# Linear attention in a decoder kernel: heads dealt over four strips of rows

**Trace summary.** The page is one execution under the profiler, slowest core; times in us unless marked ns, Lnnn a source line. Parts: engine busy times, 40 slices in busy tenths (PEclk is TensorE's granted clock), DMA queues, the critical chain, the costliest instruction groups (busy, mean ns, idle before and its releaser), DMA issues. The chain is left out here.

```text
span 2600.9 us, 37476 instructions
## 1 busy us (share of the span) xinstructions
PE 2227.2 (86%) x12648; PEld 1618.7 (62%) x12648; DVE 1417.5 (55%) x4103; ACT 1053.6 (41%) x2653; POOL 699.6 (27%) x673
## 2 busy tenths in 40 slices
PE   7995399978869959996699799687899799899898
PEld 5773277755547748884378666354465587465687
DVE  3565022246658957757133567544777443777455
ACT  3443011126525620045034166343567543567532
POOL 1012411110004424411634200264444200434111
PEclk9997699979969979997899899899999899999899
DMA  9114211067000010030254401400000000000000
GB/s 228 49 62 167 90 43 51 17 143 70 1 7 1 1 43 1 19 134 1 94 149 128 134 18 25 156 18 25 9 1 1 1 1 1 1 1 1 21 25 21
DMA packets 112236, 127.29 MB, mean 49 GB/s; under 512 B 46516, under 2 KB 100022, under 8 KB 110257
## 3 DMA queue, kind: packets, MB, share of 16 engines
q1 hardware_dynamic: 103312, 103.91, 15.0%
q0 software_dynamic: 8736, 20.99, 2.2%
HBM read 79.93 MB, written 47.90 MB: 49 GB/s over the span
## 5 line engine op out<-in xcount | busy, mean ns | idle before, releaser
L461 PE MATMUL bank<-weights,work 128*128 128x256 f32 (+5 forms) x1768 | 454.0, 394 | 18.8 <-DVE weights L2542 8.1
L461 PE MATMUL bank<-work,weights 128*128 128x256 f32 (+2 forms) x1552 | 393.4, 405 | 19.3 <-DVE work L4784 12.1
L461 PEld LDWEIGHTS bank<-weights,work 128*128 128x128 f32 (+2 forms) x1768 | 319.8, 192 | 101.6 <-issue 49.5
L461 PEld LDWEIGHTS bank<-work,weights 128*128 128x128 f32 x1552 | 293.9, 194 | 90.9 <-DVE work L4784 16.2
L845 POOL TENSOR_TENSOR work<-work,minus_half 128x2 f32<-128x2 f32 x96 | 69.5, 724 | 831.3 <-DVE work L838 831.3
L461 PE MATMUL bank<-weights,x_feat 128*128 128x512 f32 (+2 forms) x576 | 211.2, 500 | 14.8 <-ACT weights L4388 9.1
L870 ACT COPY x_feat<-bank 128x512 f32<-128x512 f32 x80 | 46.6, 585 | 300.8 <-PE bank L862 300.8
L461 PEld LDWEIGHTS bank<-weights,x_feat 128*128 128x128 f32 x576 | 106.0, 196 | 72.5 <-issue 48.3
L4412 ACT ACTIVATE work<-work 128x128 f32<-128x128 f32 (+1 forms) x256 | 137.2, 545 | 0.2
L1775 DVE TENSOR_TENSOR work<-bank,work 128x384 f32<-128x384 f32 (+1 forms) x64 | 31.4, 491 | 189.7 <-ACT work L1693 189.7
L461 PE MATMUL bank<-x_feat,weights 128*128 128x256 f32 (+3 forms) x400 | 117.2, 470 | 20.2 <-PEq L247 15.5
(11 more groups left out here) (460 smaller groups left out, 4549.7 us busy)
## 6 DMA issues: line engine op xcount, KB each, us to landing
weights<-in_weights SPq DMA_DIRECT2D x1, 12296.0 KB
weights<-in_weights SPq DMA_DIRECT2D x1, 9360.0 KB
weights<-in_weights SPq DMA_DIRECT2D x1, 8488.0 KB
work<-rows_in SPq DMA_DIRECT2D x62, 129.0 KB
rows_in<-ident SPq DMA_DIRECT2D x2, 3968.0 KB, 43.5
weights<-rows_back SPq DMA_DIRECT2D x8, 768.0 KB, 5.3
work<-rows_in SPq DMA_DIRECT2D x8, 645.0 KB, 4.2
rows_in<-ident SPq DMA_DIRECT2D x2, 2560.0 KB, 33.7
```

Source lines behind the costliest of these rows:

```text
L461: ins = nc.tensor.matmul(out, lhsT, rhs, start=(i == 0), stop=(i == len(pairs) - 1))
```

**Starting point.**

| | us |
|---|---|
| median of 3 runs | 2607.65 (2602.79 to 2610.49) |
| the profiled execution | 2602.64, span 2600.9, mean granted clock 0.927 |
| TensorE matmul busy | 2227.2 (86%) |
| VectorE busy | 1417.5 (55%) |
| ScalarE busy | 1053.6 (41%) |
| GpSimd busy | 699.6 (27%) |

**Computes.**

```python
q = silu(x @ Wq.T + bq).reshape(B, L, H, d).transpose(0, 2, 1, 3)   # B, H, L, d = 8, 16, 256, 16
k = silu(x @ Wk.T + bk).reshape(B, L, H, d).transpose(0, 2, 1, 3)
v = (x @ Wv.T + bv).reshape(B, L, H, d).transpose(0, 2, 1, 3)
# over chunks of 128 tokens:
kv_chunk = einsum('bhncd,bhnce->bhnde', kc, vc); S = cumsum(kv_chunk, axis=2) - kv_chunk
k_sum = kc.sum(axis=3);                          z = cumsum(k_sum, axis=2) - k_sum
scores = where(tril, einsum('bhnid,bhnjd->bhnij', qc, kc), 0)
num = einsum('bhnij,bhnje->bhnie', scores, vc) + einsum('bhnid,bhnde->bhnie', qc, S)
den = einsum('bhnid,bhnid->bhni', qc, cumsum(kc, axis=3)) + einsum('bhnid,bhnd->bhni', qc, z)
out = num / maximum(den, 1e-3)
x = layernorm(x + out @ Wo.T + bo)
```

**Change tried.** A unit now takes every second head of eight (heads 8m + s, 8m + 2 + s, 8m + 4 + s and 8m + 6 + s), so that its four heads lie on the four strips of 32 rows. Each head has a bank of its own, with 384 columns: the first 128 keys against all 256 queries, and the second 128 keys against the last 128. The mask is a tile of 384 columns with ones in its middle third. VectorE multiplies banks 0 and 1 with it. ScalarE copies banks 2 and 3 plain, and GpSimd then clears the masked elements of the two blocks of each in SBUF. The products wait for VectorE and for GpSimd. The normalised output is written to the unit's heads by a stride of two. One new semaphore, S.masked, shares the storage of an old one. The rest of the diff:

```diff
@@ -876,7 +876,7 @@
     return t // every if t >= 0 and t % every == 0 and t // every < count else None
 
 
-def heads_out(nc, K, A, weight, X, Z, least=None):
+def heads_out(nc, K, A, weight, X, Z, least=None, heads_of=lambda n: slice(4 * n, 4 * n + 4)):
 
     S = K.S
     c = Names()
@@ -949,7 +949,7 @@
             sums = den[:, u % 2, :, :]
         nc.vector.reciprocal(inverse[:, u % 2, :, :], sums).then_inc(S.sums_done, 1)
         v.wait_ge(S.sums_done, u + 1)
-        nc.vector.tensor_tensor(o[:, b % 2, :, 4 * n:4 * n + 4, :], turned[:, :, :, 0:HD],
+        nc.vector.tensor_tensor(o[:, b % 2, :, heads_of(n), :], turned[:, :, :, 0:HD],
                                 inverse[:, u % 2, :, :].unsqueeze(3).broadcast_to([P, 2, 4, HD]), ALU.mult
                                 ).then_inc(S.out_stored, 1)
 
@@ -979,15 +979,17 @@
     UNITS = B * QUADS
     BACK = LEAD + 3
     STEPS = QUADS * (B - 1) + BACK + 8
-    SEEN, AHEAD, X, Y, Z = (0, 1), (2, 3), (4, 5), 6, 7
+    X, Y, Z = (4, 5), 6, 7
     above = K.weights[:, words(0):words(0) + 9 * 1024]
     kT = above[:, 0:1024].rearrange("p (b k t) -> p b k t", b=2, k=KT)
     qz = above[:, 1024:3072].rearrange("p (b s k t) -> p b s k t", b=2, s=2, k=KT)
     vh = above[:, 3072:5120].rearrange("p (b i h c) -> p b i h c", b=2, i=2, h=H)
-    sT = above[:, 5120:9216].rearrange("p (u r i s t) -> p u r i s t", u=2, r=2, i=2, s=2)
-    seen, parity, hidden_bias = A(P), A(2), A(2, KT)
+    sT = above[:, 5120:8192].rearrange("p (u j t) -> p u j t", u=2, j=4)
+    seen = above[:, 8192:8576]
+    parity, hidden_bias = A(2), A(2, KT)
     zeros = A(D)
-    c = heads_out(nc, K, A, W["wo"], X, Z, least=1e-3)
+    c = heads_out(nc, K, A, W["wo"], X, Z, least=1e-3,
+                  heads_of=lambda n: slice(8 * (n // 2) + n % 2, 8 * (n // 2) + 8, 2))
 
     def sync(sp):
         follow_weights(sp, K, 0)
@@ -1008,12 +1010,23 @@
         nc.gpsimd.memset(seen, 1.0).then_inc(S.pool_step, 1)
         nc.gpsimd.memset(vh, 0.0).then_inc(S.pool_step, 1)
         p.wait_ge(S.pool_step, 2)
-        nc.gpsimd.affine_select(out=seen, in_=seen, compare_op=ALU.is_ge, fill=0.0, base=0, pattern=[[1, P]],
-                                channel_multiplier=-1)
+        for at in (0, 2 * P):
+            nc.gpsimd.affine_select(out=seen[:, at:at + P], in_=seen[:, at:at + P], compare_op=ALU.is_ge, fill=0.0, base=0,
+                                    pattern=[[1, P]], channel_multiplier=-1)
         nc.gpsimd.memset(vh[:, :, :, :, HD:HD + 1], 1.0).then_inc(S.pool_step, 1)
+        def mask_late(u):
+            p.wait_ge(S.pair1_stored, u + 1)
+            for j in range(2, 4):
+                own = sT[:, u % 2, j, :].rearrange("p (c t) -> p c t", c=3)[:, 0:3:2, :]
+                ins = nc.gpsimd.affine_select(out=own, in_=own, compare_op=ALU.is_ge, fill=0.0, base=0,
+                                              pattern=[[0, 2], [1, P]], channel_multiplier=-1)
+            ins.then_inc(S.masked, 1)
+
         weights_are_in(p, K, 0)
         p.wait_ge(K.inputs_loaded, 32)
         for t in range(STEPS):
+            if (u := at_step(t - LEAD, 1, UNITS)) is not None:
+                mask_late(u)
             if (b := at_step(t - BACK - 5, QUADS, B)) is not None:
                 c.power(p, b)
             if (b := at_step(t, QUADS, B)) is not None:
@@ -1048,26 +1061,26 @@
             if u:
                 pe.wait_ge(S.pair0_stored, u)
                 pe.wait_ge(S.pair1_stored, u)
-            for banks, at, tile, q in ((SEEN, 0, 0, 0), (AHEAD, 0, 0, 1), (SEEN, 2 * P, 1, 1)):
-                for r in range(2):
-                    rows = slice(32 * (2 * (n % 2) + r), 32 * (2 * (n % 2) + r) + 32)
-                    ins = nc.tensor.matmul(K.bank[banks[r]][:, at:at + 2 * P].rearrange("p (s t) -> p s t", s=2),
-                                           kT[rows, b % 2, n // 2, tile * P:(tile + 1) * P],
-                                           qz[rows, b % 2, :, n // 2, q * P:(q + 1) * P], start=True, stop=True)
+            m, s = divmod(n, 2)
+            for tile, at in ((0, 0), (1, L)):
+                for j in range(4):
+                    rows = slice(32 * j, 32 * j + 32)
+                    ins = nc.tensor.matmul(K.bank[j][:, at:at + L - tile * P], kT[rows, b % 2, m, tile * P:(tile + 1) * P],
+                                           qz[rows, b % 2, s, m, tile * P:L], start=True, stop=True)
             ins.then_inc(S.scores_done, 1)
 
         def products(u):
             b, n = divmod(u, QUADS)
             pe.wait_ge(S.pair0_stored, u + 1)
-            pe.wait_ge(S.pair1_stored, u + 1)
+            pe.wait_ge(S.masked, u + 1)
             if n == 0:
                 pe.wait_ge(S.v_stored, b + 1)
             c.free(pe, u)
-            for tile, at in ((0, 0), (1, P)):
+            m, s = divmod(n, 2)
+            for tile, at in ((0, 0), (1, L)):
                 for j in range(4):
-                    ins = nc.tensor.matmul(c.out_rows(u, j)[:, at:L], vh[:, b % 2, tile, 4 * n + j, :],
-                                           sT[:, u % 2, j // 2, tile, j % 2, 0:L - at],
-                                           start=tile == 0, stop=tile == 1)
+                    ins = nc.tensor.matmul(c.out_rows(u, j)[:, tile * P:L], vh[:, b % 2, tile, 8 * m + 2 * j + s, :],
+                                           sT[:, u % 2, j, at:at + L - tile * P], start=tile == 0, stop=tile == 1)
             ins.then_inc(S.out_done, 1)
 
         weights_are_in(pe, K, 0)
@@ -1112,20 +1125,19 @@
                                            bias=W["bk"][:, 0, m:m + 1])
             ins.then_inc(S.k_stored, 1)
 
-        def store_ahead(u):
+        def store_late(u):
             a.wait_ge(S.scores_done, u + 1)
             if u >= 2:
                 a.wait_ge(S.out_done, u - 1)
-            for r in range(2):
-                ins = nc.scalar.copy(sT[:, u % 2, r, 0, :, P:L],
-                                     K.bank[AHEAD[r]][:, 0:2 * P].rearrange("p (s t) -> p s t", s=2))
+            for j in range(2, 4):
+                ins = nc.scalar.copy(sT[:, u % 2, j, :], K.bank[j][:, 0:3 * P])
             ins.then_inc(S.pair1_stored, 1)
 
         weights_are_in(a, K, 0)
         a.wait_ge(S.gate_done, 1)
         for t in range(STEPS):
             if (u := at_step(t - LEAD, 1, UNITS)) is not None:
-                store_ahead(u)
+                store_late(u)
             if (b := at_step(t, QUADS, B)) is not None:
                 store_q(b)
             if (b := at_step(t - 1, QUADS, B)) is not None:
@@ -1154,10 +1166,8 @@
             v.wait_ge(S.scores_done, u + 1)
             if u >= 2:
                 v.wait_ge(S.out_done, u - 1)
-            for r in range(2):
-                ins = nc.vector.tensor_tensor(
-                    sT[:, u % 2, r, :, :, 0:P], K.bank[SEEN[r]][:, :].rearrange("p (k s t) -> p k s t", k=2, s=2),
-                    seen.rearrange("p (k s t) -> p k s t", k=1, s=1).broadcast_to([P, 2, 2, P]), ALU.mult)
+            for j in range(2):
+                ins = nc.vector.tensor_tensor(sT[:, u % 2, j, :], K.bank[j][:, 0:3 * P], seen, ALU.mult)
             ins.then_inc(S.pair0_stored, 1)
 
         weights_are_in(v, K, 0)
```

More of the change, by code:

```diff
@@ L160, in signals_of_odd_turns @@
     S.row_loaded_0 = S.sq_stored = sem("odd_row_loaded_0_or_sq_stored")
-    S.row_loaded_1 = sem("odd_row_loaded_1")
+    S.row_loaded_1 = S.masked = sem("odd_row_loaded_1_or_masked")
     S.row_loaded_2 = sem("odd_row_loaded_2")
```

**Forecast.** The prediction took TensorE to bound the first sublayer; a unit's scores falling from 1.56 to about 1.04 us would save about 16.5 us over 32 units, with the added work off the path, giving 2591 us, range 2584 to 2600.

**After the run.** Run time went down by 0.57%.

The changed kernel takes 2589.24 us (median of 4 runs, 2587.53 to 2594.83); the kernel before took 2606.18 us beside it. The ratio is 0.9943, with a 95% interval of 0.9928 to 0.9957, so about 14.9 us are gained (0.0057 x 2606, with an interval of 11.2 to 18.8); the two medians lie 16.9 us apart. The forecast was 2591 us, with a range of 2584 to 2600.

A forecast was written before the change was run, and what follows sets the result against it.

The forecast's parts named there:

- TensorE sets the pace, so its time comes off the whole: First sublayer, 80 to 100 us: TensorE busy 20.00 of 20.00 us, so time saved there shortens the whole unless a new wait intervenes.
- A unit's scores fall from 1.56 to about 1.04 us, 16.5 us over 32 units: First sublayer's score matmuls: eight products on four strips, 0.60 us plus 0.44 us a unit, saving about 16.5 us.
- GpSimd's and ScalarE's added work lies off the path: Score copies and selects: they end about 2.2 us after the scores, with some 4 us in hand before their products.
- The strongest way to the other side: Scores and products: weight loads don't overlap, GpSimd costs 0.8 us a unit, 0.3 us saved; 2624 us; chance of slower 0.03.

**Why the prediction was right.**

**The cause.** The gain is the score matmuls of four heads running side by side on four strips of rows. With the deal of heads put back alone, so that a unit's four heads lay on two strips, and with the bank a head, the narrower stores and GpSimd's clearing all kept, the kernel took 2608.1 us against 2606.2 us before any change; with four strips it took 2589.2 us. The same sixteen instructions held up the next matmul for 1.61 us on two strips and for 0.86 us on four, and a batch of four units took 18.99 us and 16.30 us (18.52 us before any change). The Trainium skill ("TensorE: Matmul & The Clock Gate", Part 3, "Measured speedup vs the span model") gives 3.07 times the speed for four row tiles of 512 columns; no run here packs four against one, but from two to four the runs show 1.61 / 0.86 = 1.87.

**TensorE sets the pace, so its time comes off the whole: right.** It was busy for 20.00 of 20.00 us before the change and for 19.75 after, both at a granted clock of 1.00, the 2.4 GHz level. In this stretch the saving was not eaten by the clock.

**A unit's scores fall from 1.56 to about 1.04 us, 16.5 us over 32 units: right in kind, and too small a saving.** They fell to 0.94 us. The forecast added 0.60 us for the eight instructions of 256 columns, by a rate of 0.075 us borrowed from another stage's scores on four strips, and 0.44 us for the eight of 128, an estimate of 0.055 us each. Both were a little high. In the changed kernel a unit's four rounds start at 83.188, 83.508, 83.723 and 83.833 us and the next matmul at 84.053: 0.32 + 0.215 = 0.54 us go to the columns of 256, and 0.11 + 0.22 = 0.33 us to those of 128. The groups' busy time (23.7 / 256 = 0.093 us and 13.3 / 256 = 0.052 us an instruction) hides this, since the two groups overlap. What the next matmul sees is 1.50 us before and 0.86 us after, 0.64 us a unit, which would be 20.5 us over 32 units and not 16.5.

**What gave part of it back, and was not in the forecast.** In one step of four the gap is 1.18 us and not 0.86 us: ScalarE's four activations of the queries, 1.93 us, are not done when TensorE comes back for their bank. In the kernel before they were done 0.45 us ahead. This new wait takes 0.32 us from each of six batches, 1.9 us in all. A batch of four units in the middle of the stage went from 18.52 us (82.52 to 101.04) to 16.30 us (78.67 to 94.97), 2.22 us less. Over the whole stage the gaps from the start of a unit's scores to the next matmul add up to 48.5 us before and 32.0 us after, 16.5 us less. Besides the 1.9 us, the second unit saved nothing (2.18 us either way, behind ScalarE's first activations), and the profiled run paused for 1.0 us within one unit's scores (57.59 us); of the four other runs on four strips one shows a pause there too, and three don't. From first scores to last products 16.0 us were left, and the measured times show about 14.9 us by the ratio and 16.9 by the medians. So the mechanism was the one forecast, but that the sum came out so near is partly luck: a saving that was put 4 us too low and losses of about the same size that were not in the sum.

**GpSimd's and ScalarE's added work lies off the path: right but for 0.55 us.** The copies and selects of heads 2 and 3 were forecast to end about 2.2 us after the scores, with some 4 us in hand. Two copies and two selects ended 1.84 us after the next matmul had begun (84.05 to 85.89), and the products that need them began 4.5 us later. Without the selects the kernel took 2587.7 us, with a ratio to the kernel before of 0.9936 against 0.9943, within each other's intervals. But GpSimd's small operation for the layernorm now stands behind the selects in its program; once, as the stage ran out, TensorE waited 0.55 us for the normalisation that needs it (144.29 us), and without the selects it didn't. With VectorE masking all four heads the kernel took 2593.6 us, a ratio of 0.9953, and TensorE waited 3.6 us in all for it. The division of the stores is thus at most a small part of the gain.

**The strongest way to the other side did not come.** It had the weight loads not overlapping over four strips and the products held back by 0.8 us a unit, 2624 us in all. Neither happened: no wait of the products for the selects shows, and the loads of four strips start within 0.02 us of each other in the trace (83.186 to 83.206), and the load engine is busy for 0.74 us a unit, under the matmuls.

**What to carry to other kernels.**

Matmuls with 32 rows of weights are worth dealing so that all four strips have equal lists. In these runs the length of the fullest strip's list set the time; the number of instructions counted for little (on two strips, twelve held up the next matmul for 1.50 us and sixteen of the same columns in sum for 1.61 us), and the three orders of issue that were tried gave 0.86 to 0.89 us. Every run had each bank written from one strip only; sharing a bank between strips was not tried. Price such a block by the start of the next matmul and not by the groups' busy times, which overlap. Then look for the engine that had been hidden just behind TensorE: here an activation that had 0.45 us in hand became a wait of 0.24 us. When an experiment is meant to take strips away, move the data to fewer strips, since another order of issue took none away here.

**What the runs showed of the hardware that was not expected.**

- Matmuls on different strips overtake each other, by their starts in the trace. With the instructions issued head by head, all four heads' 256 columns started within 0.04 us, ahead of head 0's 128 columns, which stood second in the program and started 0.54 us later; the unit took 0.95 us against 0.94 us, and the kernel 2586.0 us. With two heads first and then the other two it was 0.95 us and 2588.4 us. The Trainium skill ("TensorE: Matmul & The Clock Gate", Part 3, "The mechanism") has matmuls in strict order in start and end; the measurement decides, and here the starts did not follow the program across strips.
- VectorE's normalisation of 128x256, from SBUF to SBUF, takes about 0.40 us an operation by itself. The change delayed GpSimd's addition for the next batch behind the selects, so that it ran from 78.22 to 79.50 us beside the normalisation, and the first of two operations, started at 78.64 us, took 1.01 us until 79.65 us, the second 0.40 us. That is in line with the Trainium skill ("SBUF — State Buffer", "Who interferes with whom"), by which a VectorE operation in a mode with two ports waits until GpSimd's ends; the trace shows the longer time, and neither the wait nor the mode, and the first operation ended only 0.15 us after the addition, less than the 0.40 us it needs alone. Without the selects the addition was over before the normalisation began (77.13 and 77.50 us), and the operations took 0.40 us. In the middle of the stage it cost nothing, since VectorE was off the path.
- A VectorE product of 128x384 with one input in PSUM took 0.55 us with the mask in SBUF, and a GpSimd select of 128x256 0.41 us, against 0.29 us for 128x128.
